# One-hots that interleave two edge slots instead of four in a graph layer's count table

**Profile.** How to read it: one execution, slowest core, us unless ns; L and a number is a source line. 1 busy time by engine, 2 the same in 40 slices (tenths; PEclk the granted TensorE clock), 3 DMA queues, 4 the chain that set the end, 5 groups by cost and what they waited for, 6 DMA issues and landing times. The chain is left out here.

```text
span 4237.7 us, 73676 instructions
## 1 busy us (share of the span) xinstructions
PE 3973.2 (94%) x21504; PEld 2581.2 (61%) x21505; DVE 2379.9 (56%) x6888; ACT 1642.1 (39%) x2438; POOL 1821.7 (43%) x1641
## 2 busy tenths in 40 slices
PE   0499999989999999999999993999999999999999
PEld 0255555544444444444444442888888888888888
DVE  3688888812222222222344445777777777777776
ACT  0255555511111111111000001666666666666665
POOL 1444444411111111111111113777777777777776
PEclk8688888889999999999999996999999999999999
DMA  6133333343333333333444440000000000000001
GB/s 135 48 111 118 116 109 124 109 168 139 139 140 140 125 137 136 136 136 121 161 164 164 164 149 3 1 0 0 0 0 0 0 0 0 0 0 0 0 0 61
DMA packets 176182, 344.80 MB, mean 81 GB/s; under 512 B 121715, under 2 KB 150885, under 8 KB 151040
## 3 DMA queue, kind: packets, MB, share of 16 engines
q1 hardware_dynamic: 144170, 255.31, 18.1%
q10 hardware_dynamic: 19062, 87.47, 5.5%
q0 software_dynamic: 12896, 1.38, 0.6%
HBM read 255.56 MB, written 88.51 MB: 81 GB/s over the span
## 5 line engine op out<-in xcount | busy, mean ns | idle before, releaser
L1482 PE MATMUL h_ps<-w_scan,zt 128*128 128x256 f32 x5880 | 1411.2, 380 | 0.0
L1482 PEld LDWEIGHTS h_ps<-w_scan,zt 128*128 128x128 f32 x5880 | 1054.4, 191 | 109.2
L1011 PE MATMUL acc<-h_split,strips 128*128 128x512 f16 x4802 | 1049.4, 380 | 19.3 <-DMA strips<-count_tab 18.2
L1448 POOL TENSOR_TENSOR h<-h,scan_h 128x1792 f32<-128x1792 f32 x210 | 841.0, 4005 | 18.7 <-ACT h L1376 18.7
L1410 DVE SCALAR_TENSOR_TENSOR scan_h<-h_ps,zrs,b_up 128x256 f32 (+1 forms) x1421 | 621.0, 472 | 391.9 <-PE h_ps L1482 389.7
L1011 PEld LDWEIGHTS acc<-h_split,strips 128*128 128x128 f16 x4802 | 470.8, 98 | 585.2 <-DMA strips<-count_tab 12.7
L593 PE MATMUL win_ps<-hot_key,hot_src 128*128 128x294 f16 x2156 | 596.2, 441 | 55.4 <-DVE hot_key L565 51.7
L1068 ACT ACTIVATE low<-acc 128x256 f32<-128x256 f32 x147 | 56.5, 384 | 1481.7 <-PE acc L1011 1481.7
L1115 DVE TENSOR_TENSOR total<-acc,low 128x256 f32<-128x256 f32 x147 | 62.4, 424 | 869.6 <-POOL low L1166 869.6
L1011 PE MATMUL acc<-state,strips 128*128 128x512 f16 x2401 | 528.6, 380 | 6.6 <-DMA strips<-count_tab 5.4
L1472 PE MATMUL zt_ps<-ident,z 128*128 128x128 f32 x2940 | 460.5, 274 | 65.7 <-ACT z L1389 65.7
(11 more groups left out here) (144 smaller groups left out, 2244.7 us busy)
## 6 DMA issues: line engine op xcount, KB each, us to landing
strips<-count_tab SPq DMA_DIRECT2D x147, 1568.0 KB, 6.5
count_tab<-strip ACTq DMA_DIRECT2D x49, 1568.0 KB, 5.6
ev<-key_tab SPq DMA_DIRECT2D x686, 2.0 KB, 1.6
ev<-key_tab POOLq DMA_DIRECT2D x392, 2.0 KB, 3.7
state<-in_x_dram SPq DMA_DIRECT2D x1, 6144.0 KB
x_in<-in_x_dram ACTq DMA_DIRECT2D x48, 128.0 KB, 6.8
out_dram<-scan_h SPq DMA_DIRECT2D x6, 896.0 KB
key_tab<-keys SPq DMA_DIRECT2D x1, 1664.0 KB, 22.9
```

The lines of the kernel that those rows point to most:

```text
L1011: last = nc.tensor.matmul(acc[r][:, :], strips[:, r, s * P:(s + 1) * P], h_ab[i % 2][:, s, :], start=s == 0, stop=s == T - 1)
L1448: nc.gpsimd.tensor_tensor(h2[:, u, :, :], h2[:, u, :, :], scan_h[:, bass.ds((k % G) * TS, TS), :], ALU.add).then_inc(h2_done, 1)
L1482: last = nc.tensor.matmul(h_ps[j][:, a * D:(a + 1) * D], zt[:, u, 4 * j + 2 * a + c, :], w_scan[:, c, :], start=c == 0, stop=c == KC - 1)
```

**Old kernel.**

| what | value |
|---|---|
| median of 3 runs | 4228.1 us (4227.8 to 4231.93) |
| the profiled execution's own time | 4239.35 us |
| its span | 4237.7 us |
| TensorE busy, whole span | 3973.2 us (94%) |
| VectorE busy, whole span | 2379.9 us (56%) |
| ScalarE busy, whole span | 1642.1 us (39%) |
| products of the count table, first to last start | 168.0 to 860.2 us |

**Reference program.**

```
row, col = edges and one self loop per node;  deg = count of col
norm = deg[row]**-0.5 * deg[col]**-0.5
for i in 3 layers:
    h = x @ W[i];  h = segment_sum(h[row] * norm, col) + b[i]
    x = relu(layernorm(h) * gamma[i] + beta[i])
x = x0 + x                       # layers were given layernorm(x0)
for 30 steps on layernorm(x):    # the feed-forward part, also with a residual
    h = silu(h + 0.01 * tanh(h));  h = layernorm(h) * w + b;  h = h @ W.T + b
```

**Modification.** The one-hot buffers have their innermost dimension cut from four elements (two windows by two slots) to two (the two slots of one window), and one more window index outside. The columns that one product reads, for weights and for moving data, lie 2 elements of f16, 4 bytes, apart instead of 4 elements, 8 bytes. The comparisons of VectorE write the same number of elements in as many instructions; the iotas they compare with are half as wide, and the broadcast operand repeats two elements instead of four.

```diff
--- before.py
+++ after.py
@@ -64,7 +64,6 @@
     WG = W_ALL // WP
     assert WP * WG == W_ALL
     NG = WPT // GW
-    GC = GW * WC
     assert NG * GW == WPT and NG % 2 == 1
     KEYS = WIN * T
 
@@ -114,8 +113,8 @@
         sigma = sb(gnn, "sigma", [P, L, 2])
         iota_row = sb(gnn, "iota_row", [P, P])
         iota_h = sb(gnn, "iota_h", [P, KEYS], F16)
-        iota_row_g = sb(gnn, "iota_row_g", [P, P, GC], F16)
-        iota_g = sb(gnn, "iota_g", [P, T, WIN, GC], F16)
+        iota_row_g = sb(gnn, "iota_row_g", [P, P, WC], F16)
+        iota_g = sb(gnn, "iota_g", [P, T, WIN, WC], F16)
         iota_part = sb(gnn, "iota_part", [P, 1])
         ones_h = sb(gnn, "ones_h", [P, 1], F16)
         half_tile = sb(gnn, "half_tile", [P, 2, L])
@@ -216,8 +215,8 @@
                            allow_small_or_imprecise_dtypes=True).then_inc(base_made, 1)
                     g.iota(iota_row[:, :], [[1, P]], base=0, channel_multiplier=0, allow_small_or_imprecise_dtypes=True)
                     g.iota(iota_h[:, :], [[1, KEYS]], base=0, channel_multiplier=0, allow_small_or_imprecise_dtypes=True)
-                    g.iota(iota_row_g[:, :, :], [[1, P], [0, GC]], base=0, channel_multiplier=0, allow_small_or_imprecise_dtypes=True)
-                    g.iota(iota_g[:, :, :, :], [[1, T], [T, WIN], [0, GC]], base=0, channel_multiplier=0,
+                    g.iota(iota_row_g[:, :, :], [[1, P], [0, WC]], base=0, channel_multiplier=0, allow_small_or_imprecise_dtypes=True)
+                    g.iota(iota_g[:, :, :, :], [[1, T], [T, WIN], [0, WC]], base=0, channel_multiplier=0,
                            allow_small_or_imprecise_dtypes=True)
                     g.iota(iota_part[:, :], [[0, 1]], base=0, channel_multiplier=1, allow_small_or_imprecise_dtypes=True)
                     g.memset(neg_half[:, :], -0.5)
@@ -466,8 +465,8 @@
             key_f = sb(ph, "key_f", [P, WPT, WC])
             src_row = sb(ph, "src_row", [P, 2, WPT, WC], F16)
             first_key = sb(ph, "first_key", [P, WPT])
-            hot_key = sb(ph, "hot_key", [P, NG, KEYS, GC], F16)
-            hot_src = sb(ph, "hot_src", [P, 2, NG, P, GC], F16)
+            hot_key = sb(ph, "hot_key", [P, WPT, KEYS, WC], F16)
+            hot_src = sb(ph, "hot_src", [P, 2, WPT, P, WC], F16)
             strip = sb(ph, "strip", [P, 2, T, P], F16)
             win_ps = [ps(ph, f"win_ps{i}", [P, GW, 512]) for i in range(2)]
             xr = sb(ph, "c_xr", [P, 2, D])
@@ -527,10 +526,9 @@
                     v = nc.vector
                     v.tensor_scalar(first_key[:, :], iota_row[:, 0:WPT], float(WIN * T), None, ALU.mult).then_inc(base_ch, 1)
 
-                    def in_groups(buf, u, g, n, rows):
-
-                        return buf[:, u, g * GW:(g + n) * GW, :].rearrange("p (g j) c -> p g (j c)", j=GW)\
-                            .unsqueeze(2).to_broadcast([P, n, rows, GC])
+                    def per_row(buf, u, g, n, rows):
+
+                        return buf[:, u, g * GW:(g + n) * GW, :].unsqueeze(2).to_broadcast([P, n * GW, rows, WC])
 
                     def stage(k, u):
                         t = k - 4
@@ -556,15 +554,16 @@
                         dve.wait_ge(keys_made, 3 * k + 3)
                         v.tensor_scalar(first_key[:, :], first_key[:, :], float(P * T), None, ALU.add).then_inc(base_ch, 1)
 
-                        v.tensor_tensor(hot_src[:, u, :, :, :], iota_row_g[:, :, :].unsqueeze(1).to_broadcast([P, NG, P, GC]),
-                                        in_groups(src_row, u, 0, NG, P), ALU.is_equal).then_inc(src_made, 1)
+                        v.tensor_tensor(hot_src[:, u, :, :, :], iota_row_g[:, :, :].unsqueeze(1).to_broadcast([P, WPT, P, WC]),
+                                        per_row(src_row, u, 0, NG, P), ALU.is_equal).then_inc(src_made, 1)
                         for g in range(0, NG, 2):
                             n = min(2, NG - g)
                             if late(k, 1):
                                 dve.wait_ge(win_done, (k - 1) * NG + g + n)
-                            v.tensor_tensor(hot_key[:, g:g + n, :, :],
-                                            iota_g[:, :, :, :].rearrange("p s d c -> p (s d) c").unsqueeze(1).to_broadcast([P, n, KEYS, GC]),
-                                            in_groups(key_rel, u, g, n, KEYS), ALU.is_equal).then_inc(hots_made, 1)
+                            v.tensor_tensor(hot_key[:, g * GW:(g + n) * GW, :, :],
+                                            iota_g[:, :, :, :].rearrange("p s d c -> p (s d) c").unsqueeze(1)
+                                            .to_broadcast([P, n * GW, KEYS, WC]),
+                                            per_row(key_rel, u, g, n, KEYS), ALU.is_equal).then_inc(hots_made, 1)
                     pipeline(dve, T, 4, 2, stage)
 
                 @block.tensor
@@ -590,8 +589,8 @@
                                     pe.wait_ge(win_out, k * NG + g - 1)
                                 for j in range(GW):
                                     for c in range(WC):
-                                        last = nc.tensor.matmul(win_ps[b][:, j, 0:KEYS], hot_src[:, u, g, :, j * WC + c],
-                                                                hot_key[:, g, :, j * WC + c], start=c == 0, stop=c == WC - 1)
+                                        last = nc.tensor.matmul(win_ps[b][:, j, 0:KEYS], hot_src[:, u, g * GW + j, :, c],
+                                                                hot_key[:, g * GW + j, :, c], start=c == 0, stop=c == WC - 1)
                                 last.then_inc(win_done, 1)
                                 if g == 2 and is_tile(k - 1) and late(k, 1):
                                     degrees(k - 1, 1 - u)
```

**After the run.** New time over old: 0.9778, so faster.

The kernel took 4135.93 us (median of 4 executions, 4129.89 to 4141.68) against 4229.82 us before (median of 4, 4227.8 to 4231.93): a ratio of 0.9778, 95% interval 0.9761 to 0.9795, that is 94 us or 2.2% faster. The profiled execution took 4133.44 us, its span is 4131.8 us. In the whole span TensorE is busy 3765.5 us (91%), VectorE 2371.1 (57%) and ScalarE 1635.8 (40%).

What follows compares the result with a forecast made beforehand. TensorE was taken to bound the count table at 14.1 us a tile, VectorE next at 11.9; 2.2 x 49 = 108 us off 4229.82 us gave 4,122 us, range 4,090 to 4,230.

Steps and rivals of the forecast that it cites:

- TensorE set the pace of the count table because its moving columns lay 8 bytes apart: While the count table is built, TensorE is busy 79.48 of 80 us; spread columns cost 0.94 ns each against 0.44.
- a product would come down to 0.13 to 0.18 us: Count table's one-hot products, from 0.277 us; below about 0.22 us TensorE stops being the limit.
- VectorE would not slow down: Count table's one-hot comparisons: as many elements as before, 10.3 us a tile, the pair itself staying whole.
- The strongest way to the other side: Repeating 4-byte pairs halves VectorE's rate: comparisons 20.6 us, tile 22.0, kernel near 4,615; possible, not likely; slower overall 0.18.
- VectorE would set the new pace, at 11.9 us a tile: In the count table VectorE, with 11.7 us of work and small waits, limits next, against 14.1 us a tile before.
- the forecast gain of 108: Count table: 2.2 us a tile over 49 tiles, 108 us off the end, since the summing stage waits for it.

**Why the prediction was right, and where one step missed.**

The kernel became 94 us faster, as forecast in direction and nearly in size (4,122 us forecast, 4135.93 measured, inside the range of 4,090 to 4,230). That the size came out so near is in part luck, as the new pace was set by something that the forecast had left out.

**That TensorE set the pace of the count table because its moving columns lay 8 bytes apart** held, and it is the main cause of the gain. With neighbouring columns read by the kernel before, and nothing changed on the other engines, the kernel took 4128.54 us; with only the moving operand's columns brought to 4 bytes it took 4132.01 us, while the weights stayed 8 bytes apart. The whole change took 4135.93 us, and 4229.82 us were measured before. The count table went from 692 to 597 us. The Trainium skill says in "SBUF — State Buffer", section "SBUF: two separate sides", that lines of 16 bytes give full bandwidth from two hits on a line. Columns of 2 bytes that lie 8 bytes apart have two hits on such a line, and yet these products took 0.277 us where those with only the moving columns 4 bytes apart took 0.182 and those with neighbouring columns 0.176; for TensorE's moving columns here the measurement decides against that rule.

**That a product would come down to 0.13 to 0.18 us** held: 0.179 us busy, and 0.176 with neighbouring columns. Eight in a row at the full clock took 1.22 us.

**That VectorE would not slow down**, although its broadcast operand now repeats 4 bytes and not 8, held: 3085 ns for the source comparison against 3084, and 1273 ns for a key comparison against 1274. The strongest way to the other side, a halved rate of the comparisons, therefore fell away.

**That VectorE would set the new pace, at 11.9 us a tile**, is the step that failed. The tile takes 12.2 us, and the sync queue sets it: 14 of a tile's 22 edge loads go out on it, and with the register reads of their addresses they fill 12.1 us. The forecast did not price that queue at all. The trace of before gave a warning: from 215 to 695 us the queue waited there 84.1 us for VectorE to free an edge buffer, over 34.8 tiles, so its own work came to (480 - 84.1)/34.8 = 11.4 us a tile, close under the forecast 11.9. But that figure would not have given 12.1 either: in the kernel after more of its issues took longer than usual, all of them while a strip's store was on its way (1.1 us a tile against 0.3), and whether the store is the cause was not tested. That the queue sets the pace is shown by two runs on the kernel after. With VectorE's source comparison halved, the kernel took 4132.9 us, within the scatter of the runs no less than with the whole comparison, and VectorE's waits for edges went from 27.2 to 90.2 us. With two of the 14 loads moved to GpSimd and VectorE's work whole, the kernel took 4099.59 us, 11.5 us a tile, and VectorE was busy 79.34 of 80 us. The term that was mis-sized is thus the new tile time, 12.2 and not 11.9 us; over 49 tiles, 597.1 against 583.1 us, this is 14 us, just what lies between the forecast gain of 108 and the measured one of 94 us. On VectorE the forecast erred the other way: with the queue relieved the tile took 11.5 us, which is 692 - 565 = 127 us off the table.

The Trainium skill says in "DMA: Bandwidth & Descriptors", section "SWDGE vs HWDGE vs iDMA", that starting DMAs from several engines saves only the time on the sequencer that starts them, "which is usually small relative to the DMA itself". This case is the other kind: a load of 2 KB landed a median of 1.7 us after its issue, but 14 of them, register reads included, held the queue for 12.1 us, and moving two to another engine was worth 36 us.

**What to carry to other kernels.**

When the busiest engine is made faster, list what every queue needs per tile as well as every engine: a DMA queue that issues many small loads has a pace of its own, and its slack is read from how long it waits, not from busy shares. That slack need not last: the sync queue's own work rose from 11.4 to 12.1 us a tile when the tiles came faster. Where one engine reads what another lays out in interleaved form, compare the cost per column with a product that reads neighbours; the spacing can cost more than the arithmetic. A new limit is shown by relieving it: work taken off the busiest engine gave 3 us here, within the scatter, two loads taken off the queue 36 us.

**What was not expected of the hardware.**

At 8 bytes a product's pace did not depend on TensorE's clock. The timeline of the kernel before has these pieces of products and, as a gauge of the clock, of the two transposes beside them:

```profile
174.35 0.40 PE L603 MATMUL c_xt_ps<-ident,c_xr 128*128 128x128 f32 x2
174.59 7.80 PE L593 MATMUL win_ps<-hot_key,hot_src 128*128 128x294 f16 x29
...
254.28 3.31 PE L593 MATMUL win_ps<-hot_key,hot_src 128*128 128x294 f16 x12
257.42 0.61 PE L603 MATMUL c_xt_ps<-ident,c_xr 128*128 128x128 f32 x2
```

The transposes took 0.40 us at one place and 0.61 at the other; the products 7.80/29 = 0.269 and 3.31/12 = 0.276 us, where the last product's own length weighs more among 12. The mean granted clock was 1.00, the level of 2.4 GHz, at the first place (174.70 to 182.30 us) and 0.50, that of 1.2 GHz, at the second (254.30 to 257.50 us). Over the whole table the median step from one product's start to the next was 0.263 us at either level. In the kernel after they follow the clock. The windows of two stretches full of products read a granted clock of 0.50 and of 1.00:

```profile
600.60:603.30 2.70, 2.70 (x15) 1.51 (x13) 2.61 (x4) 1.28 (x2) 1.50 (x3) 0.50 0.13 4
613.20:614.40 1.20, 1.20 (x15) 0.71 (x11) 1.20 (x2) 0.44 (x1) 1.05 (x3) 1.00 0.71 175
```

In the timeline, 12 products took 3.10 us in the first (0.258 us each) and 8 took 1.22 us in the second (0.153 us each).

Second, GpSimd's iotas with half the elements took longer: 1.53 us for 256 elements against 1.19 for 512, and 4.16 us for 588 against 3.00 for 1176. Their innermost run is two elements and not four; that this is the reason was not tested. They lie at the start, off the path.
